# Attention scores issued on four row groups of the PE array, shared PSUM banks, and a new order of the work in each slot

**Profile.** The page is one execution under the profiler, slowest core; times in us unless marked ns, Lnnn a source line. Parts: engine busy times, 40 slices in busy tenths (PEclk is TensorE's granted clock), DMA queues, the critical chain, the costliest instruction groups (busy, mean ns, idle before and its releaser), DMA issues.

```text
span 1264.4 us, 37849 instructions
## 1 busy us (share of the span) xinstructions
PE 1163.7 (92%) x12272; PEld 966.0 (76%) x12273; DVE 884.5 (70%) x3019; ACT 582.1 (46%) x1191; POOL 442.9 (35%) x354
## 2 busy tenths in 40 slices
PE   6479999999999999993399999999999999999886
PEld 5357777777777777773288888888888888888764
DVE  6768888898989898977355666655566655566553
ACT  4246666666666666651133333333333333333332
POOL 0000005060606060626344444544444544444432
PEclk9779999999999999995599999999999999999999
DMA  8312233343434243211123223233223223223221
GB/s 272 113 56 82 88 88 89 88 90 89 91 90 92 89 91 99 52 42 27 51 44 45 44 49 50 46 50 47 45 46 50 47 49 50 45 43 50 43 32 25
DMA packets 78793, 84.65 MB, mean 67 GB/s; under 512 B 25856, under 2 KB 68928, under 8 KB 78560
## 3 DMA queue, kind: packets, MB, share of 16 engines
q1 hardware_dynamic: 51856, 52.83, 15.3%
q0 software_dynamic: 25024, 28.79, 14.6%
q10 hardware_dynamic: 1808, 1.64, 0.4%
HBM read 52.76 MB, written 30.37 MB: 66 GB/s over the span
## 4 chain that ended last, share of the span: by engine, by line
PE 42%; issue 3%; DMA 3%; DVE 2%; ACT 1%; POOL 1%; POOLq 0%; ACTq 0%; DVEq 0%
PE bY L1246 21%; PE bH L1263 19%; PE bX L1230 2%; DMA x<-xln_rows,from_id 1%; DMA out_rows<-y,to_id 1%; DVE act_hi L1333 1%; ACT act_f L1286 1%; DVE y L1345 0%; DVE act_lo L1334 0%; POOL out_rows L1195 0%; POOL x L1204 0%; POOLq L1119 0%; DVEq L1160 0%; DVE xT L1327 0%; ACTq L1286 0%
## 5 line engine op out<-in xcount | busy, mean ns | idle before, releaser
L1286 ACT ACTIVATE act_f<-bH,b 128x256 f32<-128x256 f32 (+1 forms) x472 | 190.1, 454 | 391.4 <-PE bH L1263 381.3
L1263 PE MATMUL bH<-xT,w_ffn_hi 128*128 128x256 bf16 (+1 forms) x1888 | 301.7, 266 | 5.8 <-issue 4.0
L872 POOL DMA_INDIRECT table_rows<-entry,slot_i x128 | 152.2, 1189 | 414.2 <-issue 209.1
L1195 POOL DMA_INDIRECT out_rows<-y,to_id x109 | 180.5, 1656 | 290.9 <-DVE y L1345 125.3
L1263 PE MATMUL bH<-xT,w_ffn_lo 128*128 128x256 bf16 (+1 forms) x944 | 249.7, 266 | 0.0
L1246 PE MATMUL bY<-w_ffn_hi,act_hi 128*128 x872 | 238.2, 273 | 4.1 <-DVE act_lo L1334 2.8
L1246 PE MATMUL bY<-w_ffn_hi,act_lo 128*128 x872 | 237.7, 273 | 0.0
L1246 PE MATMUL bY<-w_ffn_lo,act_hi 128*128 x872 | 237.7, 273 | 0.0
L1333 DVE CAST act_hi<-act_f 128x512 bf16<-128x512 f32 (+1 forms) x236 | 95.3, 404 | 187.4 <-ACT act_f L1286 187.1
L1263 PEld LDWEIGHTS bH<-xT,w_ffn_hi 128*128 x1888 | 174.6, 98 | 33.5 <-issue 8.3
L1334 DVE TENSOR_TENSOR act_lo<-act_f,act_hi 128x512 bf16<-128x512 f32 (+1 forms) x236 | 153.8, 652 | 8.1
(11 more groups left out here) (211 smaller groups left out, 2019.1 us busy)
## 6 DMA issues: line engine op xcount, KB each, us to landing
w_stage<-in_w_ffn SPq DMA_DIRECT2D x32, 512.0 KB, 4.5
out_rows<-h SPq DMA_DIRECT2D x32, 204.0 KB
xln_rows<-x SPq DMA_DIRECT2D x32, 204.0 KB
h<-in_txt SPq DMA_DIRECT2D x32, 154.0 KB
h_again<-in_txt SPq DMA_DIRECT2D x32, 154.0 KB
pat<-in_patches SPq DMA_DIRECT2D x12, 384.0 KB, 5.2
table_rows<-entry,slot_i POOLq DMA_INDIRECT x128, 2.9
x<-xln_rows,from_id POOLq DMA_INDIRECT x109, 2.8
```

What stands on the lines that cost most here:

```text
L872: nc.gpsimd.indirect_dma_start(dram["table"], bass.IndirectOffsetOnAxis(ap=slot_i[0:N, b, i:i + 1], axis=0), entry[0:N, b, i, :], None).th ...
L1195: nc.gpsimd.indirect_dma_start(dram["out"], bass.IndirectOffsetOnAxis(ap=to_id[:, k % 2, h:h + 1], axis=0), y[:, k % 2, h], None, compute_ ...
L1263: mm = nc.tensor.matmul(bH[b][:, f * TILE:f * TILE + P * row_parts(u)], lhs, xT[:, at, p, kc, 0:P * row_parts(u)], start=i == 0, stop=i == ...
L1286: ins = nc.scalar.activation(act_f[:, 2 * b + f, cols], bH[b][:, f * TILE:f * TILE + P * row_parts(u)], ACT.Gelu, bias=m.b1[:, bass.ds(e * ...
```

**Starting point.**

| | kernel before |
|---|---|
| median of 3 runs | 1265.84 us |
| profiled execution | 1266.23 us, span 1264.4 us |
| PE busy, whole span | 1163.7 us (92%) |
| DVE busy, whole span | 884.5 us (70%) |
| ACT busy, whole span | 582.1 us (46%) |
| one sigmoid, 102x816 (L779) | 0.94 us |
| one square of a 102x512 product (L795) | 0.60 us |
| copy and masked copy of the turned q, k (L763, L764) | 0.50 and 0.44 us |
| one normalisation of q, k (L960) | 0.68 us |
| the scaling of x1 on DVE, both images (L1094) | 0.81 us |
| context of one image on PE (L670) | 0.91 us |

**Task.**

```python
h = concat(patches @ tok_W, txt)                       # 64 x 102 x 256
x = layernorm(h)
q, k = l2norm(heads(x @ Wq)), l2norm(heads(x @ Wk))     # 16 heads of 16
v = heads(x @ Wv)
resonance = sigmoid((q @ k.T - 0.29514) * 15.0)         # 102 x 102 per head
modulation = resonance * (q . gq)[:, None] * (k . gk)[None, :]
h = h + (modulation @ v) @ Wo + bo
logits = layernorm(h) @ Wg        # top two of 8 experts, rows placed by expert
h = h + weighted sum of the two experts' gelu MLPs (256 -> 1024 -> 256)
```

**Change tried.** Scores of one image are one call over four row groups and four banks, and one bank serves the v product, the context and the output product; another serves both transposes, the expanded gates and the logits. The expanded gates of both images are made at once and copied once. In a slot PE does the output product right behind the first transpose of q and k. The scaling of x1 goes from DVE to ACT. On DVE the choice of experts runs beside the gates, the placing beside the residual, and the inverse square root has nothing beside it; behind it come both normalisations, the first context's gate, the logits.

```diff
+        bT, bQK0, bQK1, bVC = [pb(n) for n in ("bT", "bQK0", "bQK1", "bVC")]
+        bS = ctx.enter_context(nc.psum_tensor("bS", [P, 4, 512], F32))
         bQK = [bQK0, bQK1]
         xT_ps = bT[:, 0:PAIR * KC * N].rearrange("p (b k n) -> p b k n", b=PAIR, k=KC)
-        qkT_ps = bKT[:, 0:2 * KC * N].rearrange("p (c n) -> p c n", c=2 * KC)
+        qkT_ps = bT[:, 0:2 * KC * N].rearrange("p (c n) -> p c n", c=2 * KC)
         lg_ps = bT[:, 4 * N:4 * N + PAIR * E]
...
-                    if late(n, 1):
+                    if b == 0:
+                        pe.wait_ge(q["x1T_lo"], min(s - 1, SLOTS))
+                        if ok(ROUTE + 1, SLOTS):
+                            pe.wait_ge(q["lg_read"], r)
+                    else:
                         pe.wait_ge(q["qkT_ready"], n)
...
-                def scores(pair, b, half):
...
-                    if late(n, 1) or half:
-                        pe.wait_ge(q["sig_ready"], 2 * n + half)
+                    if late(n, 1):
+                        pe.wait_ge(q["sig_ready"], 2 * n)
                     for c in range(KC):
                         for odd in range(2):
-                            for u in range(2):
-                                first = 2 * HD * (2 * half + u)
-                                rows = slice(first, first + HD * (1 + odd))
-                                mm = nc.tensor.matmul(bS[0:N, u, (2 * c + odd) * N:(2 * c + odd + 1) * N], qkT[rows, b, KC + c, :],
-                                                      (odd_qT if odd else qkT)[rows, b, c, :], start=True, stop=True)
+                            for g in range(4):
+                                rows = slice(2 * HD * g, 2 * HD * g + HD * (1 + odd))
+                                mm = nc.tensor.matmul(bS[0:N, g, (2 * c + odd) * N:(2 * c + odd + 1) * N], qkT[rows, b, KC + c, :],
+                                                      odd_qT[rows, c, :] if odd else qkT[rows, b, c, :], start=True, stop=True)
                                 if c == KC - 1 and odd:
                                     mm.then_inc(q["score_done"], 1)
+
+                def expand_gates():
+
+                    pe.wait_ge(q["gate_q_ready"], a + 1)
+                    pe.wait_ge(q["x1T_lo"], min(s, SLOTS))
+                    pe.wait_ge(q["qkT_ready"], 2 * a + 2)
+                    for b in range(PAIR):
+                        for kc in range(KC):
+                            mm = nc.tensor.matmul(xT_ps[:, b, kc, :], gate_q[0:N, b].rearrange("n h d -> n (h d)")[:, kc * P:(kc + 1) * P],
+                                                  m.ident_f[0:N, 0:N], start=True, stop=True, skip_group_check=True)
+                    mm.then_inc(q["gates_done"], 1)
 
...
                 def collapse(pair, b):
                     n = 2 * pair + b
                     if b == 0:
-                        pe.wait_ge(q["gate_q_ready"], pair + 1)
-                    if late(n, 1):
+                        pe.wait_ge(q["vgate_ready"], pair + 1)
+                        if has_p:
+                            pe.wait_ge(q["v_copied"], 2 * p + 2)
+                        elif has_o:
+                            pe.wait_ge(q["h2_ready"], o + 1)
+                    else:
                         pe.wait_ge(q["c_ready"], n)
...
                     mm.then_inc(q["col_done"], 1)
...
                 if has_a:
                     turn(0)
-                if has_p:
...
+                if has_o:
+
+                    pe.wait_ge(q["v_copied"], 2 * min(p, SLOTS))
+                    pe.wait_ge(q["c_ready"], 2 * o + 2)
...
+                    mm.then_inc(q["wo_done"], 1)
                 if has_a:
-                    scores(a, 0, 0)
...
                 if has_a:
-                    scores(a, 0, 1)
+                    turn(1)
+                if has_p:
+                    project_qk(0)
+                if ok(1, SLOTS):
+                    pe.wait_ge(q["x1_ready"], s)
+                    if has_a:
+                        pe.wait_ge(q["qkT_ready"], 2 * a + 2)
+                    elif late(s, 2):
+                        pe.wait_ge(q["x1T_lo"], s - 1)
+                    transposes(x1, q["x1T_done"])
                 if has_p:
                     project_qk(1)
+                    project_v(0)
                 if has_a:
-                    turn(1)
-                    collapse(a, 0)
-                    scores(a, 1, 0)
+                    scores(a, 1)
+                    expand_gates()
+                if has_p:
+                    project_v(1)
                 if has_r:
                     pe.wait_ge(q["x2_ready"], r + 1)
                     pe.wait_ge(q["x1T_lo"], min(s, SLOTS))
+                    if has_a:
+                        pe.wait_ge(q["cg_ready"], a + 1)
+                    elif late(r, 1):
+                        pe.wait_ge(q["lg_read"], r)
+                    transposes(rows_of_x2(r), q["x2T_done"])
+                if has_a:
+                    collapse(a, 0)
+                if has_r:
+                    pe.wait_ge(q["x2T_ready"], r + 1)
                     if late(r, 1):
                         pe.wait_ge(q["lg_read"], r)
-                    transposes(rows_of_x2(r), q["x2T_done"])
-                if has_p:
-                    project_v(0)
-                if has_a:
-                    scores(a, 1, 1)
-                if has_r:
-                    pe.wait_ge(q["x2T_ready"], r + 1)
                     for b in range(PAIR):
                         mm = exact(lg_ps[0:N, b * E:(b + 1) * E], x2T, b, m.w_gate, slice(0, E))
                     mm.then_inc(q["lg_done"], 1)
-                if has_p:
-                    project_v(1)
                 if has_a:
                     collapse(a, 1)
 
...
-                    for u in range(2):
-                        act.wait_ge(q["score_done"], 4 * n + 2 * half + u + 1)
+                    act.wait_ge(q["score_done"], 4 * n + 4)
...
+                def keep_gates():
+
+                    act.wait_ge(q["gates_done"], a + 1)
+                    if late(a, 1):
+                        act.wait_ge(q["c_ready"], 2 * a)
+                    nc.scalar.copy(cg[:], xT_ps).then_inc(q["cg_ready"], 1)
+
+                def keep_x1(b):
+                    n = s - 1
+                    if b == 0:
+                        act.wait_ge(q["x1_shift_ready"], n + 1)
+                        if late(n, 1):
+                            act.wait_ge(q["x1T_done"], n)
+                    ins = nc.scalar.activation(x1[0:N, b], h[0:N, n % 2, b], ACT.Identity, bias=mv[0:N, 0, b, 0:1], scale=ln_scale[0:N, b:b + 1])
+                    if b == PAIR - 1:
+                        ins.then_inc(q["x1_ready"], 1)
...
-                if has_o:
-                    keep_gates(o, 1)
                 if has_a:
                     keep_turned(0)
+                if ok(1, SLOTS):
+                    keep_x1(0)
+                    keep_x1(1)
+                if has_a:
+                    resonance(a, 0, 0)
+                    keep_turned(1)
+                    resonance(a, 0, 1)
                 if has_p:
                     squares_of(0)
                 if ok(1, SLOTS):
...
                     if late(s, 3):
                         act.wait_ge(q["v_done"], 2 * (s - 1) - 2)
                     nc.scalar.copy(x1T[:, (s - 1) % 2, :, 0], xT_ps).then_inc(q["x1T_hi"], 1)
-                if has_a:
-                    resonance(a, 0, 0)
+                if has_p:
+                    squares_of(1)
                 if ok(OUT + 1, SLOTS):
                     keep_x2(0)
+                if has_p:
+                    keep_v(0)
+                if ok(OUT + 1, SLOTS):
                     keep_x2(1)
-                if ok(0, SLOTS):
-                    act.wait_ge(w_loaded[s % 2], 16 * (s // 2 + 1))
-                    nc.scalar.copy(m.w_ffn_hi[:, bass.ds(s, 1)].rearrange("p o c -> p (o c)"), w_stage[:, s % 2]).then_inc(q["w_hi_ready"], 1)
                 if has_a:
-                    resonance(a, 0, 1)
+                    resonance(a, 1, 0)
+                    keep_gates()
                 if has_p:
-                    squares_of(1)
-                if has_a:
-                    keep_turned(1)
-                    keep_gates(a, 0)
-                    resonance(a, 1, 0)
+                    keep_v(1)
                 if ok(ROUTE, SLOTS):
                     r = s - ROUTE
                     act.wait_ge(q["x2T_done"], r + 1)
...
                     nc.scalar.copy(x2T[:], xT_ps).then_inc(q["x2T_ready"], 1)
-                if has_p:
-                    keep_v(0)
                 if has_a:
                     resonance(a, 1, 1)
-                if has_p:
-                    keep_v(1)
+                if ok(0, SLOTS):
+                    act.wait_ge(w_loaded[s % 2], 16 * (s // 2 + 1))
+                    nc.scalar.copy(m.w_ffn_hi[:, bass.ds(s, 1)].rearrange("p o c -> p (o c)"), w_stage[:, s % 2]).then_inc(q["w_hi_ready"], 1)
...
```

(185 more changed lines are left out.)

66 lines of the change are left out of this document (9 added, 57 removed).

**Estimate beforehand.** PE bounded attention before; after the change one DVE round sets the slot, 15.2 + 1.7 = 16.9 us against 15.45. Over some 30 slots, 1.2 us each after a discount gives +36 us: 1302 us, range 1255 to 1330.

**Effect.** The edit cost 5.5% of the run time.

The changed kernel takes 1335.74 us (median of 4 runs, 1334.01 to 1337.95); the kernel before, in runs beside it, 1265.66 us. The ratio is 1.0554, interval 1.0537 to 1.0570: slower by 70 us. The profiled execution has a span of 1333.9 us against 1264.4.

The account below looks back on a forecast made before the run.

Parts of the forecast that it names:

- Four row groups run as fast as two, but the gain will not be seen: Scores on PE: two calls replace four, PE has 1.8 us less, 13.6 us per slot, but DVE's loop hides it.
- The new order closes a round through DVE: Second context waits for the first's gating on DVE, which waits for that context; the slot becomes one DVE round, 15.2 us.
- PE's durations stay as they were: PE work in the slot: output product kept at 2.07 us, context with its semaphores at about 1.0 us.
- the sum: DVE's round: 11.9 us to root's end, plus 0.6 small operations, 1.35 normalisations, 0.35 gating, about 1.0 context: 15.2 us.
- A plain slot takes 15.2 + 1.7 = 16.9 us: Attention slot: DVE's round of 15.2 us plus a 1.7 us stall on the squares, against 15.45 us before.
- 11.9 + 1.7 = 13.6 us: DVE from its first operation to the end of the inverse root, 11.9 us, plus the 1.7 us stall.
- DVE stalls 1.7 us for the squares of the first product: DVE wants the squares at 5.2 us into the slot; PE, then ACT's sigmoids and copies, deliver them at 6.9.
- 1.2 us more per slot, "with a discount for slack that I have missed": Loss per attention slot after the discount, 1.2 us over some 30 slots, +36 us in all.
- Choice and placing fill the stall in half of the slots: On DVE, choice and placing fill the 1.7 us stall in half the slots, but no longer hide in the root's gaps.

**Why the prediction had the direction and half of the mechanism, and missed the size.**

The prediction was slower, 1302 us, in a range to 1330; measured were 1335.74 us. The direction was right and the time lies outside the range.

The main cause of the loss is a round of waits between DVE and PE that leaves PE idle in every slot, together with the low clock that PE then runs at. With the gating of the first context moved ahead of the normalisations and the idle time that was left on PE filled with matmuls that nobody reads, the kernel took 1274.7 us: 61 of the 70 us were back. The prediction had the round and not the clock. Step by step:

- *Four row groups run as fast as two, but the gain will not be seen.* Right. A scores call took 0.91 us against 0.90 us for half the work. With the scores alone put back into halves the changed kernel took 1356.0 us, so the four groups give 20 us and hide part of the loss.
- *The new order closes a round through DVE.* Right. The second context waits for the gating of the first, which stands on DVE behind the inverse square root and both normalisations, and DVE waits for that context before it opens the next slot. PE stood 2.0 us per slot for DVE at this place and DVE 1.5 us for PE; before, PE had been without a gap. With that gating alone moved ahead of the normalisations the kernel took 1295.4 us, 40 us less.
- *PE's durations stay as they were.* This step failed: the sum takes the output product at 2.07 us and the context at about 1.0 with its semaphores, and puts the low clock at nothing without a reason. PE had been busy all of 150 us in the middle of the attention stage, at a granted clock of 1.00. Now it idles 1.5 us and more in every slot, and the granted clock is 0.51 in the stretch behind: in the slot read here the second context takes 1.59 us instead of 0.91, the output product 2.63 instead of 2.07, and both lie on the round. With PE's gap filled by matmuls that nobody reads, and every wait left as it was, the changed kernel took 1304.7 us, 31 us less, where the forecast was 34 us short; a plain slot went from 17.2 to 15.8 us. The Trainium skill states in "TensorE: Matmul & The Clock Gate", What's actually happening, the two levels, 1.2 and 2.4 GHz, and that activity releases the throttle. The trace agrees with both, 0.50 to 0.51 of full behind the gap and 1.00 once PE had worked on.
- *A plain slot takes 15.2 + 1.7 = 16.9 us.* Measured 17.17, and the nearness is luck. Up to the end of the root the forecast had 11.9 + 1.7 = 13.6 us; with the gap filled, at the full clock, it took 12.8. That term was 0.8 us too large, and the low clock, which added 1.4 us to the slot, was missing.
- *DVE stalls 1.7 us for the squares of the first product.* Nearly right: 1.42 us in a plain slot. A later sigmoid on ACT cut the stall and made plain slots 0.2 to 0.6 us shorter; the whole kernel took 1331.6 us, within the noise of the changed one.
- *1.2 us more per slot, "with a discount for slack that I have missed".* This step failed too, by less. No slack of that kind shows: the slots took 17.84 us on average, 2.39 more. The forecast's own 16.9 us, taken as it stood, would have given 1.45 us over 30 slots, 1309 us.
- *Choice and placing fill the stall in half of the slots.* True of the choice (17.17 us, as a plain slot), false of the placing: 20.15 us against 15.94 before. The prediction said that they no longer hide in the root's gaps and gave that no price. One such slot in four is 0.7 us per slot on average. Part of it is a wait that the prediction did not have: DVE stands 1.7 to 3.4 us in these slots for the ranks (the matmuls that say at which place of the table a row goes), which PE now makes behind the output product; before, it did not wait for them. Putting choice and placing back into the root's gaps, with the reading of the ranks left where it was, did not help: 1340.8 us.

The two causes are one chain: the round makes the gap, the gap lowers the clock, and the lower clock lengthens the round. They overlap and do not add: 40 us came back with the gating moved, 31 with the gap filled, and 61 of 70 with the gating moved and the gaps left over filled (1274.7 us). In that kernel plain slots took 14.9 us, shorter than the 15.4 of before: that is the gain the change was capable of. The 9 us that stay are in the slots with the placing, 18.0 us or more against 15.94, and right behind them, up to 16.5. DVE waits 1.3 us for the ranks in them; moving the ranks alone was not tried. The moves of the x1 scaling and of a weight cast on ACT were not tried alone either.

**What to carry to other kernels.**

When a change lets two products share one accumulation bank, look at what now frees the bank: if it is an operation that stands late on another engine, behind that engine's longest chain, two engines that used to overlap take turns, and the parts that stand one behind the other add up to the new period. And when a change lets a saturated TensorE pause for the first time, price its work behind the pause at the lower clock as well: here the round at the full clock cost a plain slot 0.3 us, and the clock 1.4. The test is cheap, a few matmuls that nobody reads in the gap.

**What the runs showed of the hardware.**

- Matmuls of 16 and 32 rows on four row groups, each group with its own bank, took the time of two groups: 16 matmuls in 0.91 us, against 8 in 0.90.
- TensorE paused 1.5 us in a slot of 17 us, and the granted clock behind was 0.51. With two pauses of 0.43 and 0.46 us around a context of 0.91 us (busy 0.93 of 1.80 us) the granted clock in the next 4.1 us was 0.58.
- With 18 small matmuls (1.03 us) in the gap and a pause of 0.70 us left, the granted clock in the 3.6 us behind was 1.00.
- The work hit by the low clock was not always the work right behind the gap. With the gating moved the context still took 0.91 us, and the output product 2 us later took 3.45 instead of 2.07. In the changed kernel, too, the second context near 119 us took 0.91 us and the product behind it 3.37; over the next plain slots the context grew to 1.24 us and the product fell to 3.01, and near 314 us it was 1.59 and 2.63. All these slots were 17.2 to 17.4 us long.
